# First graph layer: three engines share the splitting of h, the folding of the weights and the degrees

### Which function is being tuned?

```python
deg = jnp.maximum(segment_sum(ones, dst, N), 1.0)[:, None]
for i in range(3):
    agg = segment_sum(h[src], dst, N) / deg
    z = agg @ Wl[i] + b[i] + h @ Wr[i]
    z = (z - rmean[i]) * rsqrt(rvar[i] + EPS) * gamma[i] + beta[i]
    if i != 2: z = relu(z)
    h = z + h
```

### What does the change do?

ScalarE makes pieces 1 to 6 of `hi`. GpSimd does the fold of the first layer. VectorE makes `hi` and `lo` of piece 0, then each further `lo` followed by the counts of two batches. The degrees get a buffer of their own in place of the rows of the normalisation. The other two layers keep their order.

```diff
-        degree = bn[:, 1:5, :].rearrange("p (q k) d -> p q (k d)", q=2)
+        degree = sb("degrees", [P, 2, CHUNK], F32) if layer == 0 else None
...
+                if layer == 0:
+                    for k in range(1, 7):
+                        part = slice(7 * k, 7 * k + 7)
+                        nc.scalar.copy(hi[:, part, :], h[:, part, :]).then_inc(hi_again, 1)
...
+                    chain = Chain(pool, pool_own)
+                    pool.wait_ge(w_in, 16 * 7)
+                    chain.wait(chain.issue(nc.gpsimd.tensor_tensor(gamma, gamma, rstd, ALU.mult)))
...
+                    for w in (wl, wr):
+                        for a in range(HALVES):
+                            last = nc.gpsimd.tensor_tensor(w[:, a, :], w[:, a, :], gamma, ALU.mult)
+                    last.then_inc(w_ready, 1)
...
+                def split_hi(k):
+                    nc.vector.tensor_copy(hi[:, 7 * k:7 * k + 7, :], h[:, 7 * k:7 * k + 7, :]).then_inc(hi_done, 1)
+
+                def split_lo(k, made):
+                    part = slice(7 * k, 7 * k + 7)
+                    dve.wait_ge(*made)
+                    nc.vector.tensor_tensor(lo[:, part, :], h[:, part, :], hi[:, part, :].bitcast(F32), ALU.subtract).then_inc(split, 1)
...
+                    split_hi(0)
+                    split_lo(0, (hi_done, 1))
+                    for k in range(1, 7):
+                        split_lo(k, (hi_again, k))
+                        for b in range(2 * k - 2, 2 * k):
+                            degrees(0, b)
+                    for b in range(12, BATCHES):
+                        degrees(0, b)
...
-                if layer == 0:
-                    for b in range(BATCHES):
-                        degrees(0, b)
```

More of the change, by code:

```diff
@@ L1038, in gnn_layer @@
         own, z_ps, z_read, w_in, w_ready, hi_done = (sem(n) for n in ("bn_own", "z_ps", "z_read", "w_in", "w_ready", "hi_done"))
+        hi_again, pool_own = sem("hi_again"), sem("fold_own")
         summed, degree_own, degree_ps, rows_out, last_flipped = (sem(n) for n in ("counts_summed", "degree_own", "degree_ps", "last_rows_out", "last_flipped"))
@@ L1355, in _ @@
                     combine["scalar"](act)
+            if layer == 0:
+                @block.gpsimd
+                def _(pool):
+                    bias, rstd, gamma, rmean, beta = (bn[:, i, :] for i in range(5))
+                    chain = Chain(pool, pool_own)
+                    pool.wait_ge(w_in, 16 * 7)
+                    chain.wait(chain.issue(nc.gpsimd.tensor_tensor(gamma, gamma, rstd, ALU.mult)))
+                    chain.wait(chain.issue(nc.gpsimd.tensor_tensor(bias, bias, rmean, ALU.subtract)))
+                    chain.wait(chain.issue(nc.gpsimd.tensor_tensor(bias, bias, gamma, ALU.mult)))
+                    chain.wait(chain.issue(nc.gpsimd.tensor_tensor(bias, bias, beta, ALU.add)))
+                    for w in (wl, wr):
+                        for a in range(HALVES):
+                            last = nc.gpsimd.tensor_tensor(w[:, a, :], w[:, a, :], gamma, ALU.mult)
+                    last.then_inc(w_ready, 1)
             if routed:
@@ L1419, in fold @@
                     last.then_inc(w_ready, 1)
[L1422 to L1428, removed]
                 def sums(n):
@@ L1603, in chunk @@
                             finish(n, b // 4)
+                def split_hi(k):
[4 more added lines that the diff above has]
+                    nc.vector.tensor_tensor(lo[:, part, :], h[:, part, :], hi[:, part, :].bitcast(F32), ALU.subtract).then_inc(split, 1)
+                if layer > 0:
+                    for k in range(7):
+                        split_hi(k)
+                        split_lo(k, (hi_done, k + 1))
+                        if k == 5:
+                            fold()
+                else:
+                    split_hi(0)
[6 more added lines that the diff above has]
+                        degrees(0, b)
                 per = 7 if layer == 0 else 4 * (2 + 3) + 15 + 6 if routed else 4
-                if layer == 0:
-                    for b in range(BATCHES):
-                        degrees(0, b)
                 if routed:
```

### What did one profiled run look like?

The page is one execution under the profiler, slowest core; times in us unless marked ns, Lnnn a source line. Parts: engine busy times, 40 slices in busy tenths (PEclk is TensorE's granted clock), DMA queues, the critical chain, the costliest instruction groups (busy, mean ns, idle before and its releaser), DMA issues. The chain is left out here.

```text
span 4139.5 us, 67448 instructions
## 1 busy us (share of the span) xinstructions
PE 3407.9 (82%) x14978; PEld 2529.2 (61%) x14980; DVE 2484.3 (60%) x6458; ACT 1073.3 (26%) x2364; POOL 497.3 (12%) x512
## 2 busy tenths in 40 slices
PE   0878627777666679999989999999999998799980
PEld 0555414444333258888878888887888886466650
DVE  7997779999987777777771111113333334355558
ACT  0431102478999910000000000000000000122224
POOL 1540010000000000000000000000111112542227
PEclk6987559999999889999999999999999998899995
DMA  3000001245555567777757777767777777533335
GB/s 93 1 1 31 32 20 69 101 185 218 241 241 244 210 214 240 239 245 237 247 196 261 246 244 245 244 219 257 265 256 258 261 258 247 175 97 96 96 103 159
DMA packets 225858, 754.73 MB, mean 182 GB/s; under 512 B 27616, under 2 KB 104055, under 8 KB 224207
## 3 DMA queue, kind: packets, MB, share of 16 engines
q1 hardware_dynamic: 177492, 558.61, 41.5%
q10 hardware_dynamic: 36396, 163.77, 9.7%
q0 software_dynamic: 11856, 31.03, 2.0%
HBM read 552.44 MB, written 200.85 MB: 182 GB/s over the span
## 5 line engine op out<-in xcount | busy, mean ns | idle before, releaser
L1141 PE MATMUL psum<-counts_slot,h_hi 128*128 128x512 f32 x3456 | 1113.1, 403 | 34.6 <-DMA counts_slot<-counts 34.6
L1141 PE MATMUL psum<-counts_slot,h_lo 128*128 128x512 f32 x3456 | 1071.3, 391 | 0.0
L943 PE MATMUL psum<-hot_col,hot_lane 128*128 128x512 bf16 x2208 | 582.1, 400 | 251.9 <-DVE hot_col L918 154.9
L1141 PEld LDWEIGHTS psum<-counts_slot,h_lo 128*128 128x128 f32 x3456 | 651.0, 188 | 140.0
L1141 PEld LDWEIGHTS psum<-counts_slot,h_hi 128*128 128x128 f32 x3456 | 637.4, 189 | 157.8 <-issue 36.6
L943 PEld LDWEIGHTS psum<-hot_col,hot_lane 128*128 128x128 bf16 x2208 | 308.1, 145 | 526.2 <-issue 455.3
L918 DVE TENSOR_SCALAR hot_col<-iota_h,step_cols 128x512 bf16<-128x512 f16 x2208 | 607.5, 362 | 0.0
L1466 DVE TENSOR_TENSOR z<-psum,bn_rows 128x256 f32<-128x256 f32 x147 | 62.4, 424 | 821.6 <-PE psum L1170 820.1
L1451 DVE TENSOR_TENSOR bn_rows<-bn_rows,counts_slot 128x512 f32<-128x512 f32 (+1 forms) x612 | 404.1, 660 | 51.0 <-DVE bn_rows L1451 36.7
L968 ACT COPY bucket_tiles<-psum 128x512 f32<-128x512 f32 (+1 forms) x637 | 360.6, 566 | 193.6 <-POOLq L954 173.9
L971 ACT COPY psum<-zeros 128x512 f32<-128x512 f32 x636 | 382.5, 601 | 0.1
(11 more groups left out here) (324 smaller groups left out, 3687.7 us busy)
## 6 DMA issues: line engine op xcount, KB each, us to landing
counts_slot<-counts SPq DMA_DIRECT2D x576, 768.0 KB, 4.1
counts<-bucket_tiles ACTq DMA_DIRECT2D x180, 768.0 KB, 3.3
w<-in_L_ffn_w SPq DMA_DIRECT2D x32, 512.0 KB, 10.0
slot_x<-slot_rows SPq DMA_DIRECT2D x113, 129.0 KB, 2.2
row_plus_b<-in_L_ffn_b SPq DMA_DIRECT2D x113, 128.0 KB, 3.0
counts<-bucket_tiles ACTq DMA_DIRECT2D x12, 1024.0 KB, 3.9
token_rows<-token_out SPq DMA_DIRECT2D x48, 256.0 KB, 2.7
counts_slot_last<-counts SPq DMA_DIRECT2D x36, 256.0 KB, 2.7
```

The source lines that it names most:

```text
L943: nc.tensor.matmul(mem.psum[:, bass.ds(bank, CHUNK)], hot_lane[:, j, :, i], hot_col[:, j, i, :], start=False, stop=False, skip_group_check ...
L1141: last = nc.tensor.matmul(sums_of[parity(n)][a][:, :], form(rows[:, s, a * P:(a + 1) * P]), form(cells), start=start, stop=stop)
```

### How fast was the old version?

| what | value |
|---|---|
| profiled execution, its own time | 4142.3 us |
| span of its trace | 4139.5 us |
| TensorE matmul busy | 3407.9 us (82%) |
| VectorE busy | 2484.3 us (60%) |
| ScalarE busy | 1073.3 us (26%) |
| GpSimd busy | 497.3 us (12%) |
| load of one batch of counts, issue to landing, median | 4.1 us |
| share of the DMA engines busy, 1476 to 1479 / 1479 to 1482 / 1482 to 1494 us | 0.89 / 0.02 / 0.00 |
| GpSimd sum of 128x256 f32 elements (L1933), mean of one | 968 ns |

### What was predicted before the run?

TensorE's wait for counts was taken to bound the first chunk; ending near 1518 instead of 1532.8 saves 15 us at most, less 1.5 us for transfers and slowed adds: 13.4 us, giving 4132.5 us, from 4127 to 4139.

### Did it help?

Change in run time: -0.28%.

The kernel after took 4131.72 us (median of 11 runs), the kernel before, beside it, 4143.32 us: a ratio of 0.9972, 95% interval 0.9964 to 0.9980, or 11.6 us less. The prediction was 4132.5 us, 13.4 us under the 4145.89 us of the first three runs.

The account below looks back on a forecast made before the run.

Parts of the forecast that it names:

- The main cause: First layer's first chunk: TensorE idles 14.43 us for counts, since slots reload only after VectorE's adds, begun after all splits and fold.
- The total: Whole kernel: 13.4 us less, giving 4132.5 us; faster by over 0.2% was given 0.83.
- Little is given back: Later chunks: they keep TensorE busy throughout, so little of the first chunk's gain, 15 us at most, is lost.
- What matters more is the order: VectorE, first chunk: first adds behind the second low part, near 1471.5, matter more than removing six 1.09 us high parts and fold.
- The prediction's sum: First chunk: VectorE takes 6.8 us per two batches and low part, five times from 1471.5; chunk ends near 1518, not 1532.8.
- The fold on GpSimd: First layer: the fold is removed from VectorE and is needed only at the second chunk.
- transfers and slowed adds: First chunk: transfers meeting the weight loads and slowed adds together take 1.5 us off the gain.
- The rival that all three engines slow each other: First chunk: ScalarE and GpSimd slow VectorE by half over 35 us; last load 17 us later, 4149 us; within 0.2% 0.14.

### Why was the prediction right in its total, and where a step was wrong?

**The main cause: confirmed.** In the first chunk TensorE stood idle for 14.43 us, because a slot (one of the four buffers for counts) is reloaded only when VectorE has added its counts, and VectorE began that after all its splitting. After the change that stop is gone and four short ones are left, 2.8 us together. TensorE's idle time fell by 11.7 us, the chunk became 12.1 us shorter (66.4 to 54.3 us), and the kernel 11.6 us faster (4143.32 to 4131.72 us).

**The total: closer than the gain, by luck.** The forecast took 13.4 us off 4145.89 us, the median of three runs of the kernel before. The gain is 11.6 us, 1.8 us less, but over eleven runs the median of the kernel before is 4143.32 us, 2.6 us lower. The two misses offset each other, and the forecast of 4132.5 us is off by 0.8 us only.

**"Little is given back" in the later chunks: right.** The layer as a whole is 11.6 us shorter, so about 0.5 us at most is given back in the chunks behind the first.

**"What matters more is the order": wrong.** The prediction held the place of the adds, ahead of the later low parts, to matter more than the work taken off VectorE. With the order alone, all high parts and the fold on VectorE, the chunk took 61.1 us and the kernel 4137.97 us; with the relief alone and the adds behind all low parts it took 58.0 us and the kernel 4134.68 us. So of the 12.1 us the order by itself keeps 5.3 us and the relief by itself 8.4 us: each is part of the cause, they overlap, and the relief is the larger part. The prediction's sum did use VectorE's pace after the change; what it did not ask is what the order is worth at the old pace. Freeing the first slots early only helps if VectorE then keeps up. TensorE takes 2.7 us per batch; with a high part between every two batches VectorE needs 7.7 us for two, and slots come too slowly. Without it the two take 6.6 us, and TensorE, which began with four batches in the slots, is held up for 2.03 us in all (with the fold on VectorE).

**The fold on GpSimd: mis-sized.** The prediction counted the fold as removed and took off 1.5 us for transfers and slowed adds together. The slowing alone measured 3.0 us: beside GpSimd three adds took 3.52 and 3.20 us for 2.15 us, and two low parts 2.33 us for 2.03 us. The add that frees the last slot ended 45.3 us behind the first split (1467.74 to 1513.06 us), not the 43.7 us forecast; with no fold at all it ended at 42.3 us and the chunk took 51.3 us, against 54.3 us, so these 3.0 us were on the path. With the fold back on VectorE the chunk took 54.6 us and the kernel 4131.67 us: GpSimd gave nothing that the kernel's time shows. Taken in this order, the 12.1 us are 5.3 us from the order, 6.5 us from ScalarE's six high parts and 0.3 us, which one profile cannot tell from nothing, from GpSimd's fold. The transfers that meet the weight loads were seen too: one load of counts took 8.3 us, not 4.1 us, and held TensorE for 0.43 us.

The Trainium skill, SBUF — State Buffer, section "Who interferes with whom", says that a VectorE instruction with two inputs in SBUF, the on-chip memory, contends with a GpSimd instruction that reads SBUF. This trace agrees: adds and low parts both have two such inputs and were slowed, the add from 692 ns to 1109 ns (median of the seven that began from 1482.9 to 1491.8 us).

**The rival that all three engines slow each other: half seen.** It priced a slowing by half over 35 us at 17 us. The adds did become slower by half, but only beside GpSimd, for 10 us. Beside ScalarE, which copied from 1467.4 to 1477.1 us, VectorE's first two low parts took 2.03 and 2.02 us and three adds 2.14 us, as ever, and ScalarE's six copies took 1.68 to 1.69 us each. The same section of the Trainium skill says that ScalarE waits for no one at these ports, and that VectorE's contention is with GpSimd; the trace agrees with 2.02 us beside ScalarE and 2.33 us beside GpSimd.

### What carries over to other kernels?

Where a slow engine frees the buffers of a fast one, look at both the time of its first release and its pace between releases: here moving the release ahead shortened the chunk by 5.3 us, and taking six high parts off between the releases by 6.5 us more. Before moving an operation to GpSimd, ask what VectorE does at that moment: two-input work there was slowed by as much as was taken away (3.0 us for 3.2 us). The move to ScalarE cost VectorE nothing: six pieces of 1.68 us ran beside it without slowing it. And hold what a profile names as the end of a wait against what the program waits for: two stops of TensorE were put down to low parts that their batches did not need.

### What did the runs show of the hardware?

GpSimd and VectorE hold each other up in both directions: one 128x256 operation of GpSimd took 1.06 us beside adds, which it slowed from 0.69 to 1.11 us, and 2.40 us beside a low part, which it slowed only from 2.03 to 2.33 us. VectorE takes 0.42 us for the same operation. TensorE, after its stop of 3.94 us in the kernel with the relief alone, started again with a first pair of products of 1.19 us, at a granted clock of 0.50 (1.2 GHz) from 1489 to 1495 us; after stops of 0.4 to 2.0 us the first pair took 0.70 us. Behind the 14.43 us stop in the kernel before, and behind one of 5.29 us in the kernel with the order alone, the pair took 1.19 us too. A load of counts of 768 KB took 8.3 us, and not the usual 4.1 us, while the weights and the rows of the normalisation were on their way.
